# The place of the value accumulator's copy in ScalarE's order behind each exp

### What does this kernel compute?

```python
# x: 1600 tokens x 512; ctx: 5776 keys x 512; 16 heads of 32
xn = layernorm(x)
q = fq_sym((xn @ Wq + bq) / sqrt(32), per head and token)
k, v = split(ctx @ Wkv + bkv)
k = fq_sym(k, per key and head);  v = fq_sym(v, per column over all keys)
a = softmax(q @ k.T)                  # 16 heads, 1600 x 5776
a = round(a / (rowmax(a) / 255)) * (rowmax(a) / 255)
x = x + (a @ v) @ Wp + bp
# then a quantised feed-forward layer of width 1408, which the change does not touch
```

### What does the change do?

`values_out(i - LAG + 1)`, the copy of the value product three steps back, moves from the end of ScalarE's step i to the place directly behind its exp. It stood behind `k_high`, `k_round`, the unit copies of step i + 1 and the copies of the output projection, and stands ahead of all of them afterwards. What each instruction waits for is unchanged.

```diff
                                scale=-1.0, accum_out=ZB[:, i:i + 1]).then_inc(M["s_exp"], 1)
+                if i >= LAG - 1:
+                    values_out(i - LAG + 1)
                 for g, b in dve_batches.get(i - K_SPLIT, []):
                     k_high(g, b)
                 for g, b in dve_batches.get(i - K_CAST, []):
                     k_round(g, b)
                 for u in UNITS.get(i + 1, []):
                     unit_out(*u)
...
                 if i == NA - 2:
                     transposed(0)
-                if i >= LAG - 1:
-                    values_out(i - LAG + 1)
```

### What did one profiled run look like?

How to read it: one execution, slowest core, us unless ns; L and a number is a source line. 1 busy time by engine, 2 the same in 40 slices (tenths; PEclk the granted TensorE clock), 3 DMA queues, 4 the chain that set the end, 5 groups by cost and what they waited for, 6 DMA issues and landing times.

```text
span 1915.5 us, 40494 instructions
## 1 busy us (share of the span) xinstructions
PE 1668.9 (87%) x16216; PEld 1133.2 (59%) x16216; DVE 1697.5 (89%) x2665; ACT 1372.3 (72%) x1324; POOL 1450.2 (76%) x1166
## 2 busy tenths in 40 slices
PE   7997988888988888888888888898878888779998
PEld 6884666655556656645666566444445545358776
DVE  6769999989999999999989999999989989876665
ACT  2447898988788888887788888877778778632322
POOL 1342889888998988989988889999997887732332
PEclk9999999998799999967999999655788989789999
DMA  5668889896999889969997999787979977742221
GB/s 175 218 202 200 173 165 206 176 200 129 190 173 207 163 179 195 188 129 193 170 194 155 193 177 191 133 167 148 184 150 168 199 162 143 150 109 50 65 56 45
DMA packets 851482, 309.87 MB, mean 162 GB/s; under 512 B 784928, under 2 KB 813920, under 8 KB 851168
## 3 DMA queue, kind: packets, MB, share of 16 engines
q1 hardware_dynamic: 851296, 307.29, 78.1%
HBM read 74.25 MB, written 39.58 MB: 59 GB/s over the span
## 4 chain that ended last, share of the span: by engine, by line
DVE 31%; PE 26%; issue 14%; POOL 13%; DMA 9%; ACT 5%; SPq 2%; POOLq 0%; DVEq 0%; ACTq 0%
DVE S L1119 27%; POOL PT L1368 10%; DMA PP<-Pr 7%; PE PS L741 5%; PE PS L637 5%; PE PK L578 3%; PE PK L792 3%; PE PS L605 2%; ACT Pr L946 2%; PE PO L656 2%; PE PK L580 2%; PE PK L679 1%; PE PO L580 1%; SPq L522 1%; PE PO L578 1%
## 5 line engine op out<-in xcount | busy, mean ns | idle before, releaser
L1119 DVE TENSOR_SCALAR_CACHE_REDUCE S<-PS,SQN 128x1536 f32<-128x1536 f32 (+1 forms) x768 | 1286.9, 1714 | 63.7 <-PE PS L637 50.7
L1368 POOL CAST PT<-PP 128x1536 uint16<-128x1536 uint8 (+1 forms) x800 | 1103.6, 1424 | 124.7 <-DMA PP<-Pr 122.2
L946 ACT ACTIVATE Pr<-S,MS 128x5888 uint8<-128x5888 f32 x200 | 1041.8, 5209 | 217.9 <-DVE MJ L1141 145.1
L637 PE MATMUL PS<-KT,QT 96*128 96x512 bf16 (+1 forms) x2496 | 726.7, 418 | 127.4 <-DVE S L1119 115.7
L656 PEld LDWEIGHTS PO<-VI,PT 128*128 128x128 f16 x9200 | 350.9, 99 | 318.6 <-issue 160.1
L656 PE MATMUL PO<-VI,PT 128*128 128x32 bf16 x9200 | 366.9, 181 | 78.6 <-ACT AO L902 66.6
L637 PEld LDWEIGHTS PS<-KT,QT 96*128 96x128 bf16 (+1 forms) x2496 | 211.4, 105 | 339.4 <-issue 162.7
L578 PE MATMUL PK<-WG,CT 128*128 128x128 f32 (+1 forms) x1288 | 221.6, 303 | 6.0 <-DMA CT<-ctxt 5.4
L580 PE MATMUL PK<-CT,WG 128*128 128x128 f32 (+1 forms) x1288 | 212.9, 294 | 0.0
L578 PEld LDWEIGHTS PK<-WG,CT 128*128 128x128 f32 (+1 forms) x1288 | 174.2, 199 | 8.3 <-issue 7.0
L580 PEld LDWEIGHTS PK<-CT,WG 128*128 128x128 f32 x1288 | 168.0, 194 | 1.7 <-issue 0.6
(11 more groups left out here) (154 smaller groups left out, 1441.5 us busy)
## 6 DMA issues: line engine op xcount, KB each, us to landing
CT<-ctxt SPq DMA_DIRECT2D x180, 256.0 KB, 3.3
k_rows<-KS SPq DMA_DIRECT2D x44, 512.0 KB, 4.3
q_rows<-QS SPq DMA_DIRECT2D x13, 512.0 KB, 4.2
W13F<-w13T SPq DMA_DIRECT2D x12, 352.0 KB, 3.7
PP<-Pr SPq DMA_TRANSPOSE x200, 6.0
XT<-x SPq DMA_DIRECT2D x12, 256.0 KB, 3.3
XR<-x SPq DMA_DIRECT2D x12, 256.0 KB, 3.4
base_rows<-XO SPq DMA_DIRECT2D x12, 256.0 KB, 3.4
```

Of the source, the lines that this page charges most:

```text
L637: last = pe.matmul(PS[n % 2][p0:p0 + r, f:f + w], QT[h % 3][0:PARTS * HD, q0:q0 + r], KT[h % 3][0:PARTS * HD, c * CHUNK + f:c * CHUNK + f ...
L946: act.activation(Pr[i % 2].rearrange("p t q b -> p t b q"), S[i % 2].rearrange("p (t b q) -> p t b q", b=2, q=P), ACT.Exp, bias=MS[:, i % ...
L1119: v.tensor_scalar(S[i % 2][:, c * CHUNK:c * CHUNK + CW[c]], PS[n % 2][:, 0:CW[c]], neg_step, None, ALU.mult, ALU.min, accum_out=MN[:, i % ...
L1368: gp.tensor_copy(PT[i % 2][:, 2 * t0:2 * t1, :].rearrange("p (t b) q -> p t b q", b=2), PP[i % 2][:, t0:t1, :].bitcast(U8).rearrange("p t ...
```

### What were the times without the change?

| what | value |
|---|---|
| time, median of 3 runs | 1907.74 us (1907.58 to 1912.82) |
| profiled execution, its own time | 1917.34 us |
| its span | 1915.5 us |
| VectorE busy | 1697.5 us (89%) |
| TensorE busy, matmuls | 1668.9 us (87%) |
| GpSimd busy | 1450.2 us (76%) |
| ScalarE busy | 1372.3 us (72%) |
| from 300 to 1450 us of the span, chain of work that ended last | line 1119 on VectorE 29.2%, issue 17.7%, line 1368 on GpSimd 14.9%, transposes of the exp 10.2% |

### What did the forecast say?

The prediction took the loop to be bound mainly by VectorE's evictions, which now and then wait for TensorE's scores. A gain of 9 us minus a cost of 4 made 5 us less: 1903 us, range 1890 to 1914.

### Did it help?

Run time stayed within half a per cent, down by 0.36%.

| kernel | median, us | runs | ratio to before, 95% interval |
|---|---|---|---|
| before, timed beside it | 1907.58 | 13 | |
| with the change | 1901.88 | 13 | 0.9964 (0.9946 to 0.9981) |

The change made the kernel 0.36% faster: by the ratio 0.0036 x 1907.58 = 6.9 us, with an interval of 3.6 to 10.3 us; the two medians alone differ by 5.7 us. The profiled execution took 1903.86 us, its span is 1902.0 us. VectorE was busy for 1695.1 us, GpSimd for 1448.0 and ScalarE for 1371.0, each within 0.2% of before; TensorE for 1659.8 us, 9.1 us less than before at a granted clock of 0.902 instead of 0.895. The spans of the two profiled executions lie 13.5 us apart, about twice the measured gain, since that of before took 1917.34 us, longer than any of its 13 timed ones. Differences between the two traces are therefore read for where the time goes, not for how much it is worth.

The account below looks back on a forecast made before the run.

Parts of the forecast that it names:

- the moved copy of the value product matters only by way of TensorE: In the loop the moved copy can matter only through TensorE, whose value product waited for it 66.6 us in 59 cases.
- of 0.97 us of waiting only about 0.3 us is won: At TensorE's first value part: about 0.3 us gained in each of 59 cases, 18 us together.
- half of it, 9 us: Of TensorE's 18 us, half, 9 us, reaches the end, since VectorE does not wait for TensorE in every step.
- keys rounded later cost 4 us through GpSimd: GpSimd's waits for rounded keys: 33 times 0.25 us longer, 8 us, half of it on the chain, 4 us lost.
- The way to the other side: ScalarE idles before key work, product ending after the exp: 16 us lost against 4 gained, 1920 us; slower over 0.3%: 0.20.

### Why was the prediction right?

The forecast was 1903 us with a range of 1890 to 1914, 5 us less than before. Measured were 1901.88 us and a gain of 6.9 us (3.6 to 10.3). The range was wide: it also holds the time of before, 1907.58 us, so that the time fell into it says little. The steps say more.

The main cause is that the first part of TensorE's value product no longer waits for ScalarE's copies of the projection units (blocks of 128 keys, projected during the attention). With the new order of ScalarE left as it is, and only that wait put back on TensorE, the kernel took 1912.34 us, 1.0019 of before (0.9997 to 1.0041), against 0.9964 (0.9946 to 0.9981) for the change. With the value copy placed behind the key work, ahead of only the unit copies and those of the output projection, it took 0.9961 of before (0.9937 to 0.9985), so passing the unit copies is enough for a gain of that size.

- That the moved copy of the value product matters only by way of TensorE: right. With the wait put back on TensorE, ScalarE's new order by itself gained nothing. ScalarE's waits for the unit and for the value product together were 72.1 us before, 63.7 with the change and 75.6 with the wait put back.
- That of 0.97 us of waiting only about 0.3 us is won, since the matmuls of the next quarter of a unit, right behind the value part, wait for the unit's copies: right. In one step followed in both traces the value part came 1.61 us earlier and the quarter unit 0.36 us. Over the span, 66.6 us of waits ahead of the value part became 12.8, and 0.5 us of waits behind it became 37.6. The sum fell by 16.7 us, where 59 cases of 0.3 us had made 18.
- That half of it, 9 us, reaches the end: of the right size, but the half was a guess, and 6.9 of 16.7 us is 0.4. In the two traces TensorE gave 14.6 us of the 16.7 back in longer waits for VectorE's evictions and GpSimd's parts, and VectorE, whose evictions are the largest part of the chain in the loop, waited 11.1 us less for scores (56.6 to 45.5 us). The spans of these two executions differ by 13.5 us, so the 11.1 us are not the gain.
- That keys rounded later cost 4 us through GpSimd, from 33 waits longer by 0.25 us: this term was about twice too large. In the 36 steps of the attention that round keys, the rounding started 0.09 to 0.10 us after the start of the exp's accumulator read (the short instruction that closes the exp) before. With the change it was 0.16 to 0.19 us in 30 of them, 0.37 in three and 0.52 to 0.53 in three. That is 4.5 us later in all, not 8, or 0.12 us each. The copy was charged with 0.20 us, but the next ScalarE instruction starts 0.08 us after it (930.44 to 930.52), because the two overlap. The Trainium skill has this in "ScalarE: Activation LUTs", section "What ACT_TABLE_LOAD costs": back-to-back activations overlap by about 93 ns; the trace agrees with 0.09 us (0.17 less 0.08). How much of the 4.5 us reaches the end is not shown: GpSimd's wait for the rounded keys was 59.9 us before and 57.6 after, and the kernel in which the copy stands behind the key work, so that keys are not delayed, took 0.9961 of before, which can't be told from the change's 0.9964. A cost of 2 to 4 us would be hidden in these intervals.
- The way to the other side, that the product ends after the exp and ScalarE then stands still ahead of its key work: it exists but is small. ScalarE waited 10.1 us in 10 cases for the product ahead of the copy before, and 27.1 us in 29 cases after. Where key rounding follows, it came over 0.4 us later in only 3 of 36 steps, where this way had taken 0.5 us in each of 33. ScalarE's wait ahead of the next exp for VectorE's minimum was 145.1 us before and 138.8 after.

With half of the 4.5 us in place of 4 the sum would have been 9 - 2, 7 us. That it meets the measured 6.9 is no proof, since both halves are guesses and the interval holds everything from 3.6 to 10.3 us.

What stays open is how the gain divides between the wait itself and TensorE's clock. The granted clock averaged 0.906 over the 13 runs of the change, 0.904 over the 12 with the copy behind the key work, 0.904 over the 12 with the copy moved only in steps that have key work (0.9981 of before, 0.9960 to 1.0003), 0.901 over the 29 of before and 0.901 over the 12 with the wait put back. Among the 29 runs of before, one with a clock higher by 0.01 was shorter by some 9 us, so 0.005 goes with about 4.5 us. Fewer gaps on TensorE may bring fewer falls of its clock, or the clock may only reflect the times. The step that was followed in both traces shows in the changed kernel a fall behind a gap of 1.09 us (0.63 over the next 4.6 us), while before a gap of 0.97 us in the same step was followed by none. No run varied the clock by itself.

### What carries over to other kernels?

When a wait ahead of an instruction is to be taken away, look at what the instruction behind it waits for: of TensorE's 66.6 us of waits 16.7 us were to be had, because the next matmul needed the copies that had been jumped. So look at the sum of the waits on both sides of the freed piece, and not at the one wait that vanishes. That sum does not rank kernels by itself: with the copy moved only in steps that have key work it was 64.3 us, almost the 67.1 of before, while VectorE waited 45.7 us for scores, as with the full change. What counts is whether the bounding engine waits less, and the measured time decides. And when two copies trade places, charge the delayed one with the distance between the two starts, not with the copy's duration.

### What did the runs show of the hardware?

A short ScalarE copy costs the stream less than its duration: the 128x32 copy out of PSUM takes 0.17 us, and the instruction behind it starts 0.08 us after it. In the 36 steps in which key rounding follows the copy, this distance was 0.07 to 0.10 us. The copy's own length varied with its place: over 192 copies each, the median was 198 ns at the end of the step and 176 ns directly behind the exp. What makes the difference is not shown.

Splitting the one bank of the value product into two halves might take away the wait; this wasn't tried. The Trainium skill, "PSUM — Partial Sum Buffer", section "PSUM bank collisions raise a hardware error", says that TensorE writing and ScalarE reading one bank in the same partitions at once is an error even at disjoint columns. No run here shows it.
